# Depthwise convolution with channel gate on 8 cores: one first cast split over two engines, two store splits dropped, and one image's stores moved to another engine

## The edit

For pair 0 alone, the cast to `hi` is made by ScalarE (first half of the columns) and VectorE (second half) at once, both counted on a new semaphore `hi_first`; `hi_done` then counts from pair 1 on. The last two tiles are each stored by one DMA of whole rows instead of two DMAs of half rows. The first image's stores move from GpSimd to ScalarE: the store of tile u is issued in step t = u + 16, ahead of the eviction of the odd pair, which then stands behind the wait for that tile's two adds (`out_done`).

```diff
-                stores[b_] += 2 if u_ >= N * STEPS - 2 else 1
+                stores[b_] += 1
...
         def store_out(eng, u):
             b = res_buf[u][0]
-            pieces = pieces_of(u)
-            part_ = Z // pieces
-            for k in range(pieces):
-
-                eng.wait_ge(out_done, 2 * u + 2 if pieces == 1 else 2 * u + 1 + k)
-                eng.dma_start(out[u // STEPS, u % STEPS, :, part_ * k:part_ * k + part_],
-                              RES[b][:, part_ * k:part_ * k + part_]).then_inc((out_pooled if u < TAIL else out_stored)[b], 16)
+
+            eng.wait_ge(out_done, 2 * u + 2)
+            eng.dma_start(out[u // STEPS, u % STEPS], RES[b]).then_inc((out_pooled if u < TAIL else out_stored)[b], 16)
...
             for p in range(NP):
                 w_lo(p)
                 if p == 0:
+
+                    pool.wait_ge(hi_first, 2)
                     constants()
-                u = p // 2 - 1 - STEPS
-                if u >= 0 and p % 2 == 0:
-                    store_out(pool, u)
                 if p in pool_pairs:
                     x_lo(p)
-            store_out(pool, TAIL - 1)
...
             w_hi(0)
+            act.wait_ge(x_loaded[0], 16)
+            nc.scalar.activation(hi[:, 0, 0:XN // 2], patch(0)[:, 0:XN // 2], ACT.Copy).then_inc(hi_first, 1)
...
+                u = p // 2 - STEPS
+                if u >= 0 and p % 2 == 1:
+
+                    store_out(act, u)
                 evacuate(p)
...
             first_box(0)
-            x_hi(0)
-            x_lo(0)
+
+            dve.wait_ge(x_loaded[0], 16)
+            nc.vector.tensor_copy(hi[:, 0, XN // 2:XN], patch(0)[:, XN // 2:XN]).then_inc(hi_first, 1)
+            dve.wait_ge(hi_first, 2)
+            nc.vector.tensor_tensor(lo[:, slot(0)], patch(0), hi[:, 0].bitcast(f32), ALU.subtract).then_inc(lo_vec, 1)
...
                         pe.wait_ge(whi_done, p + 1)
-                        pe.wait_ge(hi_done, p + 1)
+                        if p:
+                            pe.wait_ge(hi_done, p)
+                        else:
+                            pe.wait_ge(hi_first, 2)
```

More of the change, by code:

```diff
@@ L145, in conv_se_kernel @@
         act_warm = sem("act_warm")
+        hi_first = sem("hi_first")
         x_loaded = [sem("x_loaded%d" % b) for b in range(XS)]
@@ L246, in inner @@
             return bass.AP(tab, p % 2 * 2 * TAB + BOX // 2, [[4 * TAB, P], [TAB, 2], [1, BOX]])
-        def pieces_of(u):
-            return 2 if u >= N * STEPS - 2 else 1
         def store_out(eng, u):
             b = res_buf[u][0]
-            pieces = pieces_of(u)
-            part_ = Z // pieces
-            for k in range(pieces):
-                eng.wait_ge(out_done, 2 * u + 2 if pieces == 1 else 2 * u + 1 + k)
-                eng.dma_start(out[u // STEPS, u % STEPS, :, part_ * k:part_ * k + part_],
-                              RES[b][:, part_ * k:part_ * k + part_]).then_inc((out_pooled if u < TAIL else out_stored)[b], 16)
+            eng.wait_ge(out_done, 2 * u + 2)
+            eng.dma_start(out[u // STEPS, u % STEPS], RES[b]).then_inc((out_pooled if u < TAIL else out_stored)[b], 16)
         block_ = ctx.enter_context(nc.Block())
@@ L411, in x_lo @@
             def x_lo(p):
-                pool.wait_ge(hi_done, p + 1)
+                pool.wait_ge(hi_done, p)
                 nc.gpsimd.tensor_tensor(lo[:, slot(p)], patch(p), hi[:, p % HS].bitcast(f32),
@@ L502, in x_lo @@
                     return
-                dve.wait_ge(hi_done, p + 1)
+                dve.wait_ge(hi_done, p)
                 nc.vector.tensor_tensor(lo[:, slot(p)], patch(p), hi[:, p % HS].bitcast(f32), ALU.subtract
```

## The program it belongs to

```python
xm = dwconv7(x, w7) + b7 + dwconv5(x, w5) + b5 + dwconv3(x, w3) + b3   # x: (16, 64, 256, 256) f32
y = mean(xm, axis=(2, 3))
y = relu(y @ fc1_w.T + fc1_b)
y = sigmoid(y @ fc2_w.T + fc2_b)
x_se = xm * y[:, :, None, None]
out = einsum('nchw,oc->nohw', x_se, w1x1) + b1x1[None, :, None, None]
return out + x
```

## Where the time went without the edit

| quantity | value |
|---|---|
| measured time, median of 3 | 434.81 us (434.73 to 435.79) |
| the profiled execution's own time | 433.15 us |
| its span on the slowest core (core 7) | 431.4 us |
| spans of the eight cores | 429.7 to 431.4 us |
| TensorE busy | 399.2 us (93%) |
| VectorE / ScalarE / GpSimd busy | 276.6 / 120.2 / 118.2 us |
| moved by DMA | 117.36 MB at a mean of 272 GB/s |

### One profiled run, no edit

How to read it: one execution, slowest core, us unless ns; L and a number is a source line. 1 busy time by engine, 2 the same in 40 slices (tenths; PEclk the granted TensorE clock), 3 DMA queues, 4 the chain that set the end, 5 groups by cost and what they waited for, 6 DMA issues and landing times.

```text
span 431.4 us, 8096 instructions; the slowest of 8 cores (429.7 to 431.4 us)
## 1 busy us (share of the span) xinstructions
PE 399.2 (93%) x3366; PEld 272.2 (63%) x3366; DVE 276.6 (64%) x272; ACT 120.2 (28%) x327; POOL 118.2 (27%) x120
## 2 busy tenths in 40 slices
PE   9999999999999999999999999999999878899800
PEld 4888888888888885666666666666666312223200
DVE  5545555534444446986657595768646799999920
ACT  1333434435344353333333333333333100000000
POOL 7222122212212232434445444444443000000000
PEclk9999999999999999999999999999999988756665
DMA  7796796767758548899999999999989999999997
GB/s 179 195 265 189 220 289 175 232 194 258 219 141 303 160 167 281 230 299 276 318 315 296 336 296 330 310 318 310 310 279 327 321 327 324 314 340 318 326 368 229
DMA packets 30377, 117.36 MB, mean 272 GB/s; under 512 B 3396, under 2 KB 11268, under 8 KB 22404
## 3 DMA queue, kind: packets, MB, share of 16 engines
q1 hardware_dynamic: 25076, 82.55, 64.1%
q10 hardware_dynamic: 2960, 17.51, 10.9%
q0 software_dynamic: 2304, 16.78, 10.5%
HBM read 78.32 MB, written 38.50 MB: 271 GB/s over the span
## 4 chain that ended last, share of the span: by engine, by line
PE 81%; DMA 9%; DVE 4%; issue 1%; DVEq 1%; POOL 0%; POOLq 0%
PE ps_conv L654 68%; PE ps_mix L675 9%; DMA out_tiles<-xres 5%; DMA xres<-in_residual 4%; PE ps_mix L688 3%; DVE late L521 1%; PE ps_conv L675 1%; DVE late L513 1%; DVE zT L513 1%; DVE xres L521 1%; DVEq L50 1%; PE ps_mix L683 0%; PE ps_mix L625 0%; PE ps_mix L630 0%; PE ps_mix L628 0%
## 5 line engine op out<-in xcount | busy, mean ns | idle before, releaser
L451 ACT ACTIVATE Y<-ps_conv,cbias 128x512 f32<-128x512 f32 x128 | 91.7, 731 | 202.8 <-PE ps_conv L654 192.6
L654 PE MATMUL ps_conv<-hi,whi 64*128 64x512 f32 (+1 forms) x768 | 109.8, 415 | 0.3 <-issue 0.3
L654 PE MATMUL ps_conv<-lo,whi 64*128 64x512 f32 (+1 forms) x768 | 108.1, 411 | 0.0
L654 PE MATMUL ps_conv<-hi,wlo 64*128 64x512 f32 (+1 forms) x768 | 107.7, 410 | 0.0
L408 POOL TENSOR_TENSOR wlo<-boxes,whi 128x256 fp32r<-128x256 f32 x64 | 61.2, 956 | 165.0 <-ACT whi L440 165.0
L498 DVE CAST hi<-xT 128x1089 fp32r<-128x1089 f32 x64 | 48.6, 760 | 76.1 <-DMA xT<-in_blocks 42.7
L654 PEld LDWEIGHTS ps_conv<-hi,whi 64*128 64x128 f32 (+1 forms) x768 | 78.1, 187 | 28.8 <-ACT Y L451 13.0
L654 PEld LDWEIGHTS ps_conv<-lo,whi 64*128 64x128 f32 (+1 forms) x768 | 79.7, 187 | 16.6
L654 PEld LDWEIGHTS ps_conv<-hi,wlo 64*128 64x128 f32 (+1 forms) x768 | 79.8, 188 | 16.3
L521 DVE SCALAR_TENSOR_TENSOR xres<-ps_mix,ob,xres 128x1024 f32<-128x1024 f32 x40 | 50.5, 1275 | 42.9 <-PE ps_mix L675 42.6
L504 DVE TENSOR_TENSOR lo<-xT,hi 128x1089 fp32r<-128x1089 f32 x48 | 71.0, 1479 | 1.7
(11 more groups left out here) (50 smaller groups left out, 60.4 us busy)
## 6 DMA issues: line engine op xcount, KB each, us to landing
xT<-in_blocks SPq DMA_DIRECT2D x63, 544.5 KB, 7.6
xres<-in_residual SPq DMA_DIRECT2D x23, 1024.0 KB, 11.3
out_tiles<-xres POOLq DMA_DIRECT2D x16, 1024.0 KB, 11.3
late<-in_residual SPq DMA_DIRECT2D x9, 1024.0 KB, 15.8
out_tiles<-late ACTq DMA_DIRECT2D x8, 1024.0 KB, 21.4
out_tiles<-xres ACTq DMA_DIRECT2D x6, 1024.0 KB, 24.6
boxes_scratch<-boxes SPq DMA_DIRECT2D x8, 512.0 KB, 8.8
boxes<-boxes_scratch SPq DMA_DIRECT2D x8, 512.0 KB, 10.5
```

The costliest lines, as they stand in the source:

```text
L451: nc.scalar.activation(kept(n, c + a, h), ps_conv[:, (2 * p + a) % 4].rearrange("p (j m k) -> p m k j", j=JB, k=2), ACT.Identity, bias=cbi ...
L654: last = mm(ps_conv[:, (2 * p + a) % 4], taps, window, start=(k == 0 and rb == 0 and s == 0), stop=(k == 2 and rb == 1 and s == 2))
```

## A guess before measuring

The prediction took TensorE as the limit until about 340 us, then DMA to 411 us, with the last 21 us only draining it. It summed 434.81 + 0.1 - 0.2 to about 434.7 us, range 433.3 to 436.2.

## Timing with the edit

The edit hardly moved the run time (-0.26%).

The changed kernel takes 433.5 us, the median of 14 runs (432.57 to 434.51), beside 434.82 us for 14 runs of the kernel before (433.65 to 436.15). The ratio is 0.9974, with a 95% interval of 0.9963 to 0.9984: 1.1 to 1.3 us faster, small and clear of noise.

The account below looks back on a forecast made before the run.

Parts of the forecast that it names:

- the cast: Start, pair 0: splitting it releases nothing sooner, as the first convolution matmul waits behind warm-up matmuls; 0.0 us, at most 0.3 either way.
- the moved stores: First image's stores: issued 0.2 us earlier with no eviction later, except a late eviction at step u = 0; 0 to +0.3 us.
- the whole rows: Last two tiles: the first half's store moves 1.3 us later, with only the same bytes behind it; about 0.1 us either way.
- The step that failed: Final drain: the end was taken as the moment the convolution ends plus the bytes still to move; no separate size.

## Looking back

### Why the forecast's range held and two of its three terms did not

The forecast was 434.7 us, nothing that can be measured; the measured 433.5 us (-0.26%) is inside its range of 433.3 to 436.2 us and within 0.3%, to which it gave a chance of 0.60. That is in part luck: the change is clear of noise, and two of the three terms were wrong. The sum also took off 0.2 us that none of its terms gave (0.0 for the cast, 0 to +0.3 for the moved stores, 0.1 either way for the whole rows).

Two parts of the change make the gain, about equally: the whole rows at the end (0.8 us alone) and the moved stores (0.6 us alone). What the whole rows add when the stores are moved too is less certain: the ratio is 0.9974 (0.9963 to 0.9984) with them and 0.9983 (0.9972 to 0.9994) without.

**The larger cause, and the one best shown: the last two tiles leave in whole rows and not in half rows.** The forecast said that whole rows move "the same bytes" and are worth 0.1 us either way. The bytes are the same, but the DMA time is not. On the mean of the eight cores the packets of the last two tiles took 6.7 us of all 16 DMA engines in 4 KB half rows and 5.7 us in 8 KB whole rows; at worst, with the engines full (101%) in both stretches, core 0 of the kernel before moved 352 GB/s in whole rows and 273 GB/s in half rows. With whole rows alone the kernel took 432.86 us beside 433.63 us (ratio 0.998, 0.997 to 0.9989). With all 16 tiles of the second image in half rows instead of two it took 439.48 us, 0.42 us for each further tile. With the full change, but two DMAs for each of the last two tiles, of 64 whole rows each, the kernel took 432.39 us beside 433.63 us (0.9976, 0.9955 to 0.9996), and the packets of these tiles took 5.8 us of the engines, nearly as in the changed kernel; so the number of DMAs is not what made them slow. The time behind the convolution agrees: from the first TensorE work there to the end of the span, the mean of eight cores was 96.1 us before, 96.3 with the cast alone, 96.1 with the moved stores alone and 95.8 with cast and move, all with half rows at the end; it was 95.4 with whole rows alone, 95.6 with the full change and 95.3 with the cut by partitions. The means of the two groups differ by 0.65 us.

The step that failed is the reading of a full queue as a fixed number of bytes a second. That the later start of the first half is free was not priced by itself; the gain is what is left when it is paid. Why the half rows are slower is open. With all 16 tiles in half rows the last two took only 5.4 us of the engines, and one core moved 386 GB/s in half rows at 102% of its engines, so it is not a fixed cost of each 4 KB packet.

The Trainium skill, page "DMA: Bandwidth & Descriptors", section "Why small descriptors are slow (HBM only)", names a fixed overhead of about 3 cycles per packet of 32-byte beats. An estimate from that page of the Trainium skill is 131 cycles for each 4 KB packet, 262 for two, against 259 for one of 8 KB, about 1%. Where few packets are left in the traces, in the last microseconds of a drain, the two sizes are nearly that close: 159 ns for 4 KB and 310 ns for 8 KB. In the full queue they are not (6.7 against 5.7 us), so the measurement decides, and the overhead that the Trainium skill names is not the reason for most of it. The same page of the Trainium skill, section "Rules for kernel authors", says that two transfers to disjoint partition halves are no help and share the same engines; the cut by partitions agrees, neither better nor worse than one DMA within its interval.

**The moved stores pay too, and the forecast had them at 0 to +0.3 us.** With them alone the kernel took 433.02 us beside 433.63 us (0.9984, 0.9974 to 0.9995); with the full change less the whole rows it took 432.94 us beside 433.51 us (0.9983, 0.9972 to 0.9994). The second has the split cast too; both give about 0.6 us. What the forecast said of ScalarE held: in the first step of the move the eviction waited 7.51 us for the add, the next table was ready at 171.55 us, and TensorE wanted it at 173.48. It failed in taking a request 0.2 to 0.5 us sooner as worth nothing because TensorE is full. The stretch is nearly full on DMA too (share 0.96 to 0.98 from 260 to 290 us before), and SyncE, which asks for nearly all loads in order, waits there for the stores that free the residual buffers. With the stores moved, they had landed 10.3 us after their residual add instead of 11.2 us (means of 128 stores), and SyncE waited 64 us for them instead of 75 us (mean of the cores). With the same stores asked for behind the eviction, 1.7 us after the add in the median and up to 2.4 us in place of 0.03 us, they had landed after 12.0 us, SyncE waited 81 us, and the kernel took 436.28 us beside 434.94 us (1.0029). VectorE then waited 21.7 us for blocks on the mean of the cores, instead of 12.5 with the early request and 13.2 before, and the convolution ended 1.4 us later than with the early request.

That shows that the time of the request counts; it does not show that this is the 0.6 us of the move. With the early request for every fourth store, the last one among them, and GpSimd for the rest, the stores landed as late as before (11.2 us), and the kernel took as long as before (434.94 us on both sides, 1.0005, 0.9993 to 1.0017). So in these runs the time follows the landing of the stores. But with all 16 moved only 0.4 us of the 0.9 us is the sooner request; the rest is a shorter way from request to landing (10.2 us instead of 10.7 us), and no run tells the kind of queue from GpSimd's freed time. Nor do the profiles show where the 0.6 us arrives: the convolution ended at 334.4 us on the mean of the four profiles with the moved stores, and at 334.4 us on that of the four with GpSimd's. The Trainium skill's page "DMA: Bandwidth & Descriptors", section "Latency and other measured facts", gives about 0.6 us to the first byte for DMAs asked for by ScalarE or SyncE and about 1 us for GpSimd's; no run here isolates that.

**The first cast was read right, with a flaw.** It was said to be worth 0.0 us, at most 0.3 either way, because the first convolution matmul stands behind the warm-up. With the split cast alone the ratio is 0.9992 (0.9982 to 1.0002). On cores 1, 2 and 6 of the kernel before the cast was in fact what released that matmul (idle 0.94, 0.49 and 0.86 us), and on core 0 by 0.13 us; the reading took one core for all.

The parts alone sum to 0.2 + 0.16 + 0.08 = 0.44%; the full change measured 0.26% (0.16 to 0.37). The interval of each part reaches about 0.1% to either side, so the sum is not in conflict, and the share of each is known only roughly.

### What to carry to other kernels

When the end is the drain of a full DMA queue, a split of the last stores that halves the contiguous run can cost more than its earlier start gives; here it cost about 0.4 us a tile. Storing the tile whole did as well as a split by partitions. Add up the DMA time of the packets in question, over all cores and between the same cores of two kernels: the table by stage of the slowest core compares core 7 with core 0 here and shows 281 against 301 GB/s, where core 0 by itself went from 302 to 301. Where one engine asks for the loads in order, a store that lands later delays unrelated loads behind the buffer's wait, so it has a price even while TensorE looks full; SyncE's own waits show it.

### What the runs showed of the hardware that was not expected

- In the full queue at the end, from SBUF to HBM, the last two tiles of 1 MB took 6.4 to 6.7 us of all 16 engines in 4 KB pieces (six profiles) and 5.7 to 5.8 us in 8 KB pieces (three). In one stretch of core 0 it was 273 against 352 GB/s. In kernel time a tile in 4 KB pieces cost 0.39 to 0.42 us.
- With all 16 tiles of the second image in 4 KB pieces, the last two took 5.4 us, no more than whole rows. Earlier in the same run, beside loads, 4 KB stores took 59 engine-us a MB and the loads 46, where whole rows had taken 38 and the loads 58 (380 to 411 us, all cores): the small pieces slowed the stores and sped up the loads.
- Moving 16 stores of 1 MB from GpSimd's software queue to ScalarE's hardware queue gained 0.16% alone (0.9984) and 0.17% with the split cast (0.9983). The stores had landed 10.3 us instead of 11.2 us after their add. Moving 4 of them changed neither (11.2 us, ratio 1.0005).
